# First chunk of a fused attention and feed-forward kernel: keys stored by key tile, roots on GpSimd in pairs, four row tiles side by side, last tile by halves

## Chip, cores and metric

One Trainium2 chip, 8 cores, each with 4096 of the 32768 rows. The time is that of the slowest core in device microseconds; before the change the median of 3 runs was 1268.85 us (1267.53 to 1271.22).

## What is computed

```python
# x: (4, 8192, 1024) float32; key_param_tokens, value_param_tokens: (4096, 1024)
def attn(inputs):
    scores = jnp.einsum('bld,sd->bls', inputs, key_param_tokens)
    g = jax.nn.gelu(scores, approximate=False)
    l2 = jnp.linalg.norm(g, axis=-1, keepdims=True)
    w = g / l2 * jnp.sqrt(g.shape[-1])
    return jnp.einsum('bls,sv->blv', w, value_param_tokens)

def ffn(x):                       # x_prev: the row before, zeros for the first
    xr = mu_r * x + (1.0 - mu_r) * x_prev
    xk = mu_k * x + (1.0 - mu_k) * x_prev
    r = sigmoid(einsum('btc,dc->btd', xr, W_r))
    k = einsum('btc,dc->btd', xk, W_k)
    return r * einsum('btc,dc->btd', square(relu(k)), W_v)

x = x + layernorm(attn(layernorm(x)))
x = x + layernorm(ffn(layernorm(x)))
```

## The kernel before

A core's rows go through the attention in nine chunks of three or four tiles of 128 rows. For each chunk TensorE makes all 32 score blocks (128 keys x up to 512 rows), ScalarE applies GELU, DVE squares and sums, and then TensorE multiplies with V, tile by tile. K and V are loaded once, cast to bf16, as eight blocks each (K0 to K7, V0 to V7, four key tiles a block), issued by GpSimd in that order. In the first chunk tiles 0 to 2 are therefore multiplied side by side as the V blocks land, and tile 3 follows alone; the first four tiles are normalised by DVE and ScalarE and transposed on TensorE. A tile's output is drained by DVE (statistics), GpSimd (root) and ScalarE (scaled rows), and chunk 1's scores wait until tiles 0 and 1 are drained. Then the feed-forward part runs in eight chunks of four tiles; its last tile is gated by DVE, rooted by GpSimd, scaled by ScalarE, added by GpSimd and stored.

Of the kernel before, what the change touches and what calls it, by code (L numbers as in the profile page):

```python
# [12 lines left out]
D = 1024  # L13
# [12 lines left out]
HV = 4  # L26
# [21 lines left out]
def halo_keys(c, w):  # L48
    if not HALO <= c <= HV:
        return []  # L50
    o = 9 * (c - HALO)
    first, last = ((o, o + 5), (o + 5, o + 7), (o + 7, o + 9))[w]
    return range(first, min(last, NSB))
# [5 lines left out]
def build_program():  # L59
# [31 lines left out]
    with ExitStack() as ctx:  # L91
# [6 lines left out]
        def ps(c, name, shape, dtype):  # L98
# [6 lines left out]
        s_k = [sem(f"ld_k{j}") for j in range(8)]  # L105
        s_v = [sem(f"ld_v{j}") for j in range(8)]
# [12 lines left out]
                                  sem("out_var"))  # L119
        s_half, s_root = sem("minus_half"), sem("pool_step")  # L120
# [3 lines left out]
        s_y, s_yst = sem("gated"), sem("out_scale")  # L124
        s_hg, s_hsum, s_hhl, s_hl2 = (sem("halo_g"), sem("halo_sum"), sem("halo_hilo"),
# [18 lines left out]
        half = sb(ctx, "half", [128, 1], F32)  # L144
# [25 lines left out]
        with ExitStack() as ectx:  # L170

            ps_e = ps(ectx, "ps_e", [128, 1024], F32)


        SIDE = 3
# [7 lines left out]
        FIRST_ORDER = [2, 0, 3, 1]  # L183
# [7 lines left out]
        def attn_bank(n):  # L191
            return (ps_o[1], ps_e)[n] if n < 2 else ps_o[n % 2]
# [27 lines left out]
        def sp_program():  # L220
            sp.dma_start(out=xr[0], in_=xin[0:128, :]).then_inc(s_xr[0], 16)
            sp.dma_start(out=yb[0], in_=xin[256:384, :]).then_inc(s_x0[0], 16)
            sp.dma_start(out=mur_sb, in_=mur).then_inc(s_mur, 16)
# [60 lines left out]
            sp.wait_ge(s_k[0], 16)  # L284
            for i in range(2):
                load_xa(1, i)
            for i in range(2, N1[1]):
                sp.wait_ge(s_n0, 2)
                sp.dma_start(out=yb[i - 2], in_=rows(1, i)).then_inc(s_x0[i - 2], 16)
# [57 lines left out]
            for c in range(BCH):  # L347
                if c + 2 < BCH:
                    sp.wait_ge(s_mix, 16 * (c + 1))
                    load_lnT(c + 2)  # L350
                for t in range(4):
                    u = 4 * c + t
                    if u + 3 < 32:
                        if u >= 1:
                            sp.wait_ge(s_ost[(u - 1) % 4], 16 * ((u - 1) // 4 + 1))
                        load_x1(u + 3)
                    sp.wait_ge(s_out, u + 1)
                    sp.dma_start(out=out[u * 128:(u + 1) * 128, :], in_=x1b[u % 4]
                                 ).then_inc(s_ost[u % 4], 16)
# [3 lines left out]
        def pool_program():  # L363
# [26 lines left out]
            def root(st, done, mask=None):  # L390
                nonlocal roots
                r, b = st[:, 20:21], st[:, 21:22]
                pool.tensor_tensor(out=r, in0=st[:, 14:15], in1=half, op=ALU.pow  # L393
# [39 lines left out]
            for c in range(NCH):  # L433
                if c > 0:
# [12 lines left out]
                if c == 0:  # L447
                    for i in range(N1[1]):
                        ln1_root(1, i)
                    attn_root(0, 0)  # L450
                    residual(0)
                    attn_root(0, 1)
                    residual(1)
                    ln2_root(0, 0)
                    attn_root(0, 2)
                    residual(2)
                    ln2_root(0, 1)
                    continue
# [11 lines left out]
            for u in range(32):  # L470
                out_root(u)
                pool.wait_ge(s_x1b[u % 4], 16 * (u // 4 + 1))
# [4 lines left out]
        def pe_program():  # L477

            def transpose_first(i):
                if i >= 2:  # L480
                    pe.wait_ge(s_n0, i - 1)
                else:
                    pe.wait_ge(s_n1, i + 1)
# [15 lines left out]
            def scores(c, s):  # L499
                use = c * (NSB + 1) + s  # L500
                if c == 0 and s % 4 == 0:
# [39 lines left out]
            def values(c, w, keys):  # L541
# [3 lines left out]
                for s in keys:  # L545
                    if s == (8 if c == 0 else 28) and w == 0:
# [14 lines left out]
            for i in FIRST_ORDER:  # L561
                transpose_first(i)
            for c in range(NCH):
# [29 lines left out]
            for c in range(BCH):  # L593
# [15 lines left out]
                for t in range(4):  # L609
# [14 lines left out]
                    if u >= 2:  # L624
                        pe.wait_ge(s_y, u - 1)
                    for di in range(8):
# [9 lines left out]
        def act_program():  # L636

            def first_rows(i):
                act.wait_ge(s_ln0, 1)
                act.activation(out=lnb0[i], in_=x0[i], func=AF.Identity,  # L640
                               bias=st0[:, 24 * i + 21:24 * i + 22],
                               scale=st0[:, 24 * i + 20:24 * i + 21]).then_inc(s_n1, 1)
# [36 lines left out]
            act.dma_start(out=xr[1], in_=xin[128:256, :]).then_inc(s_xr[1], 16)  # L679
            act.dma_start(out=yb[1], in_=xin[384:512, :]).then_inc(s_x0[1], 16)  # L680
            act.wait_ge(s_ones, 1)
            act.activation(out=warm, in_=ones[:, 0:2], func=AF.Gelu).then_inc(s_warm, 1)
            for i in range(2):
                first_rows(i)
            for c in range(NCH):
                for s in range(NSB):
# [9 lines left out]
                    if c > 0 and s == (5 if c == 1 else 4):  # L696
                        attn_rows(c - 1, TILES[c - 1] - 1)
                    if c == 1 and s == 8:
# [3 lines left out]
                    if c > 0 and s == 13:  # L702
# [3 lines left out]
                if c == 0:  # L706
# [5 lines left out]
                    attn_rows(0, 2)  # L712
                    ln2_rows(0, 1)
# [44 lines left out]
            ffn_rows(31)  # L758

        def dve_program():  # L760
# [14 lines left out]
            def first_stats():  # L775
                for i, landed in enumerate((s_xr[0], s_xr[1], s_x0[0], s_x0[1])):
                    dve.wait_ge(landed, 16)
                    moments(st0[:, 24 * i:24 * i + 24], x0[i])
                col = st0.rearrange("p (t k) -> p t k", k=24)
                m, q, v, sh, y0 = [col[:, :, k:k + 1] for k in (12, 13, 14, 15, 16)]  # L780
                a, y1, a2, r, b = [col[:, :, k:k + 1] for k in (17, 18, 19, 20, 21)]
                stepped(dve.tensor_scalar(out=v, in0=q, scalar1=EPS, scalar2=256.0,
                                          op0=ALU.add, op1=ALU.mult))
                stepped(dve.tensor_scalar(out=sh.bitcast(I32), in0=v.bitcast(I32), scalar1=1,
                                          scalar2=None, op0=ALU.logical_shift_right))
                stepped(dve.tensor_scalar(out=y0.bitcast(I32), in0=sh.bitcast(I32),
                                          scalar1=-1.0, scalar2=float(MAGIC),
                                          op0=ALU.mult, op1=ALU.add))
                stepped(dve.tensor_tensor(out=a, in0=y0, in1=y0, op=ALU.mult))
                stepped(dve.tensor_tensor(out=a, in0=a, in1=v, op=ALU.mult))  # L790
                stepped(dve.scalar_tensor_tensor(out=y1, in0=a, scalar=-3.0, in1=y0,
                                                 op0=ALU.add, op1=ALU.mult))
                stepped(dve.tensor_tensor(out=a2, in0=y1, in1=y1, op=ALU.mult))
                stepped(dve.tensor_tensor(out=a2, in0=a2, in1=v, op=ALU.mult))
                stepped(dve.scalar_tensor_tensor(out=r, in0=a2, scalar=-12.0, in1=y1,
                                                 op0=ALU.add, op1=ALU.mult))
                dve.scalar_tensor_tensor(out=b, in0=m, scalar=-1.0, in1=r,
                                         op0=ALU.mult, op1=ALU.mult).then_inc(s_ln0, 1)
                dve.wait_ge(s_ln0, 1)
                for i in (2, 3):  # L800
                    dve.tensor_scalar(out=lnb0[i], in0=x0[i],
                                      scalar1=st0[:, 24 * i + 20:24 * i + 21],
                                      scalar2=st0[:, 24 * i + 21:24 * i + 22],
                                      op0=ALU.mult, op1=ALU.add).then_inc(s_n0, 1)

            def first_columns(i):
                dve.wait_ge(p_tr, FIRST_ORDER.index(i) + 1)
# [158 lines left out]
            for i in FIRST_ORDER:  # L966
                first_columns(i)
# [8 lines left out]
            for c in range(NCH):  # L976
                if c > 0:
                    attn_stats(c - 1, TILES[c - 1] - 1)
                if c == 1:
                    ln2_stats(0, 2)  # L980
                    ln2_stats(0, 3)
# [3 lines left out]
                for s in range(1, NSB):  # L985
# [3 lines left out]
                    if c > 1 and s == 6:  # L989
# [5 lines left out]
                if c == 0:  # L995
                    for i in range(N1[1]):
                        ln1_stats(1, i)
                    l2_rows(0)
# [3 lines left out]
                    attn_stats(0, 2)  # L1002
                    ln2_stats(0, 1)
                    continue
                for w in range(TILES[c]):
# [10 lines left out]
                    if w == 0:  # L1016
# [3 lines left out]
                        if c == HV:  # L1020
                            halo_hi_lo()
# [3 lines left out]
                    if w >= 1:  # L1025
                        ln2_stats(c, w - 1)
                        for s in halo_keys(c, w):
                            halo_sum(s)
            for c in range(BCH):
# [17 lines left out]
            gate(31)  # L1047
# [10 lines left out]
def _block_kT(kp):  # L1058
    kT = np.asarray(kp, dtype=np.float32).T
    return np.ascontiguousarray(  # L1060
        kT.reshape(8, 128, 8, 512).transpose(2, 1, 0, 3).reshape(1024, 4096))
# [41 lines left out]
```

## Time and profile before

| what | value |
|---|---|
| median of 3 runs | 1268.85 us |
| the profiled execution | 1265.8 us |
| span of its slowest core | 1264.7 us (all cores: 1260.0 to 1264.7) |
| TensorE busy | 1226.7 us, 97% |
| DVE, ScalarE, GpSimd busy | 63%, 33%, 25% |
| score matmuls, value matmuls | 446.4 us, 433.1 us |
| granted TensorE clock, mean over the core | 0.996 |

The span runs from the first to the last instruction of the slowest core. Busy shares are averages over stages; a DMA-issuing instruction does not count as busy, and the end of a matmul is modelled.

### The profile page before, as it was taken

The page shows a single profiled execution, that of the slowest core. Times are in us where ns is not written, and L with a number is a line of the kernel's source. Part 1 is how long each engine was busy: PE and PEld are TensorE (multiplying, and loading weights), DVE is VectorE, ACT ScalarE, POOL GpSimd, SP SyncE. Part 2 cuts the span into 40 slices and gives each one's busy share as a digit, 9 for nine tenths or more (in the row PEclk, how much of TensorE's full clock was granted, in tenths as well). Part 3 has the DMA queues.
Part 4 walks back from the last instruction along what each step waited for, and adds up shares of the span by engine and source line. Part 5 has one row for each costly group of instructions (what it writes and reads, how often), then busy time and mean ns, then how long its engine had stood idle before and what let it go on. Part 6 is the DMA issues. An engine that isn't in the chain of part 4 may idle for free.

```text
span 1264.7 us, 18811 instructions; the slowest of 8 cores (1260.0 to 1264.7 us)
## 1 busy us (share of the span) xinstructions
PE 1226.7 (97%) x5990; PEld 582.0 (46%) x5990; DVE 793.5 (63%) x1360; ACT 418.1 (33%) x579; POOL 318.2 (25%) x350
## 2 busy tenths in 40 slices
PE   3998999999999999999999999999999999999996
PEld 1443554554645544444444444444444444444442
DVE  4770397785876867843863674387357666665633
ACT  1330331422423324322322332231144344433442
POOL 3000403314123032032103102211324433443333
PEclk9999999999999999999999999999999999999998
DMA  8998513312224051243123203225963444434231
GB/s 179 194 172 147 168 33 82 119 34 86 82 59 134 9 118 50 84 101 125 42 51 110 99 10 100 92 77 82 202 176 130 136 128 120 139 129 120 87 129 67
DMA packets 95153, 132.86 MB, mean 105 GB/s; under 512 B 67520, under 2 KB 67520, under 8 KB 92240
## 3 DMA queue, kind: packets, MB, share of 16 engines
q1 hardware_dynamic: 91600, 107.54, 29.1%
q0 software_dynamic: 3168, 23.07, 10.9%
q8 instruction: 50, 0.82, 0.3%
q10 hardware_dynamic: 288, 1.05, 0.3%
q14 instruction: 47, 0.39, 0.1%
HBM read 96.48 MB, written 42.21 MB: 110 GB/s over the span
## 4 chain that ended last, share of the span: by engine, by line
PE 97%; DVE 1%; DMA 1%; issue 0%; another core or an unknown queue 0%; POOL 0%; ACT 0%; DVEq 0%; POOLq 0%; ACTq 0%
PE ps_s L506 35%; PE ps_o L553 34%; PE ps_v L630 9%; PE ps_k L600 9%; PE ps_r L615 9%; PE ps_e L553 1%; DMA xr<-xin 1%; DVE st L770 0%; DVE st L771 0%; PE ps_o L485 0%; POOL x1b L474 0%; ACT zb L726 0%; DVE zb L957 0%; ACT gT L693 0%
## 5 line engine op out<-in xcount | busy, mean ns | idle before, releaser
L506 PE MATMUL ps_s<-ln1T,K_sb 128*128 128x512 bf16 (+2 forms) x2304 | 446.4, 357 | 2.5 <-ACT gT L693 1.4
L553 PE MATMUL ps_o<-V_sb,gT 128*128 128x512 bf16 x1984 | 433.1, 379 | 4.5 <-DMA V_sb<-vv 3.4
L506 PEld LDWEIGHTS ps_s<-ln1T,K_sb 128*128 128x128 bf16 x2304 | 225.8, 98 | 222.0 <-issue 5.6
L553 PEld LDWEIGHTS ps_o<-V_sb,gT 128*128 128x128 bf16 x1984 | 193.3, 98 | 236.7 <-issue 5.7
L693 ACT ACTIVATE gT<-ps_s 128x512 bf16<-128x512 f32 (+2 forms) x288 | 158.3, 550 | 280.0 <-PE ps_s L506 279.8
L861 DVE TENSOR_TENSOR tmp<-gT 128x512 f32<-128x512 bf16 (+2 forms) x279 | 188.4, 676 | 71.5 <-ACT gT L693 56.0
L869 DVE TENSOR_TENSOR acc<-acc,tmp 128x512 f32<-128x512 f32 (+2 forms) x279 | 177.0, 634 | 0.9
L393 POOL TENSOR_TENSOR st<-st,half 128x1 f32<-128x1 f32 x62 | 44.3, 715 | 429.4 <-DVE st L823 339.2
L630 PE MATMUL ps_v<-Wv_sb,kaT 128*128 128x512 bf16 x512 | 115.7, 379 | 0.0
L615 PE MATMUL ps_r<-Wr_sb,xrT 128*128 128x512 bf16 x512 | 115.7, 379 | 0.0
L600 PE MATMUL ps_k<-xkT,Wk_sb 128*128 128x512 bf16 x512 | 111.8, 379 | 0.0
L957 DVE SCALAR_TENSOR_TENSOR zb<-tb,ps_v 128x1024 f32<-128x1024 f32 x32 | 39.1, 1221 | 108.1 <-PE ps_v L630 108.1
L384 POOL TENSOR_TENSOR yb<-yb,xr 128x1024 f32<-128x1024 f32 x33 | 78.3, 2372 | 67.4 <-ACT yb L665 67.2
L474 POOL TENSOR_TENSOR x1b<-x1b,zb 128x1024 f32<-128x1024 f32 x32 | 76.3, 2386 | 61.7 <-ACT zb L726 61.7
L770 DVE BATCH_NORM_STATS2 st<-yb 128x6 f32<-128x512 f32 x37 | 25.6, 693 | 102.6 <-POOL yb L384 101.6
L665 ACT ACTIVATE yb<-ps_o,stp 128x1024 f32<-128x1024 f32 x32 | 38.6, 1205 | 145.3 <-POOL stp L401 145.2
L770 DVE BATCH_NORM_STATS2 stp<-ps_o 128x6 f32<-128x512 f32 x32 | 22.4, 699 | 97.0 <-PE ps_o L553 96.2
L676 ACT ACTIVATE ln2b<-yb,st 128x1024 bf16<-128x1024 f32 x33 | 40.9, 1239 | 120.8 <-POOL st L401 120.8
L615 PEld LDWEIGHTS ps_r<-Wr_sb,xrT 128*128 128x128 bf16 x512 | 50.1, 98 | 60.4
L630 PEld LDWEIGHTS ps_v<-Wv_sb,kaT 128*128 128x128 bf16 x512 | 50.1, 98 | 60.4
L600 PEld LDWEIGHTS ps_k<-xkT,Wk_sb 128*128 128x128 bf16 x512 | 50.0, 98 | 60.5 <-issue 0.3
L754 ACT ACTIVATE tb<-ps_r 128x1024 f32<-128x1024 f32 x32 | 32.8, 1025 | 124.6 <-PE ps_r L615 124.6
(94 smaller groups left out, 691.2 us busy)
## 6 DMA issues: line engine op xcount, KB each, us to landing
x1s<-yb SPq DMA_DIRECT2D x32, 512.0 KB, 3.0
x1b<-x1s SPq DMA_DIRECT2D x32, 512.0 KB, 3.2
out<-x1b SPq DMA_DIRECT2D x32, 512.0 KB, 2.7
xr<-xin SPq DMA_DIRECT2D x31, 512.0 KB, 4.9
xa<-xin SPq DMA_DIRECT2D x27, 512.0 KB, 5.8
ln2d<-ln2b SPq DMA_DIRECT2D x33, 256.0 KB, 2.2
K_sb<-kT POOLq DMA_DIRECT2D x8, 1024.0 KB, 35.3
V_sb<-vv POOLq DMA_DIRECT2D x8, 1024.0 KB, 82.6
```

What stands on the lines that cost most here:

```text
L384: pool.tensor_tensor(out=yb[n % 2], in0=yb[n % 2], in1=xr[n % 2], op=ALU.add).then_inc(s_x1, 1)
L393: pool.tensor_tensor(out=r, in0=st[:, 14:15], in1=half, op=ALU.pow).then_inc(s_root, 1)
L474: pool.tensor_tensor(out=x1b[u % 4], in0=x1b[u % 4], in1=zb[u % 2], op=ALU.add).then_inc(s_out, 1)
L506: i = pe.matmul(ps_s[use % 3][:, 0:COLS[c]], K_sb[:, o + d * 512:o + d * 512 + 128], ln1T[:, d * 512:d * 512 + COLS[c]], start=(d == 0), s ...
L553: i = pe.matmul(bank[:, h * 512:(h + 1) * 512], gT[:, s * 512 + o:s * 512 + o + 128], V_sb[:, s * D + h * 512:s * D + (h + 1) * 512], star ...
L600: i = pe.matmul(ps_k[use % 2], Wk_sb[:, ci * D + d * 128:ci * D + (d + 1) * 128], xkT[c % 2][:, ci, :], start=(ci == 0), stop=(ci == 7))
L615: i = pe.matmul(ps_r[:, h * 512:(h + 1) * 512], xrT[c % 2][:, ci, t * 128:(t + 1) * 128], Wr_sb[:, ci * D + h * 512:ci * D + (h + 1) * 512 ...
L630: i = pe.matmul(ps_v[u % 2][:, h * 512:(h + 1) * 512], kaT[:, di, t * 128:(t + 1) * 128], Wv_sb[:, di * D + h * 512:di * D + (h + 1) * 512 ...
L693: act.activation(out=gT[:, s * 512:s * 512 + COLS[c]], in_=ps_s[use % 3][:, 0:COLS[c]], func=AF.Gelu).then_inc(s_gel, 1)
L770: stepped(dve.bn_stats(st[:, 0:6], src[:, 0:512]))
L861: dve.tensor_tensor(out=to[:, 0:R], in0=g, in1=g, op=ALU.mult).then_inc(s_mul, 1)
L869: dve.tensor_tensor(out=acc[:, 0:R], in0=acc[:, 0:R], in1=tmp[s % 2][:, 0:R], op=ALU.add).then_inc(s_acc, 1)
```

## The change

K is laid out by key tile, so that one key tile is one contiguous piece, and K0 is loaded in four parts. The four first row loads are all issued by SyncE. The first chunk's reciprocal roots are taken on GpSimd, tiles 0 and 1 together and tiles 2 and 3 together; K1 to K3 are issued between the two, the other blocks after them. ScalarE scales tiles 0, 1 and 3, DVE tile 2, and the transposes go in the order 0, 1, 2, 3. All four tiles of chunk 0 are multiplied side by side; tiles 0 and 1 use the PSUM banks of the score ring, tile 1 starts one V block late, and the drains of tile 2 and 3 lie in chunk 1. The last feed-forward tile is multiplied, gated, scaled, added and stored by halves of 512 columns. The sums for the halo row are spread over other key ranges.

```diff
@@ roots of the first chunk, GpSimd
-            for j in range(8):
+            def first_roots(p):
+                pool.wait_ge(s_v0, p + 1)
+                col = st0.rearrange("p (t k) -> p t k", k=24)[:, 2 * p:2 * p + 2, :]
+                pool.tensor_tensor(out=col[:, :, 20:21], in0=col[:, :, 14:15],
+                                   in1=half.rearrange("p (t k) -> p t k", k=1), op=ALU.pow
+                                   ).then_inc(s_pow0, 1)
+                pool.wait_ge(s_pow0, p + 1)
+                for i in (2 * p, 2 * p + 1):
+                    pool.tensor_scalar(out=st0[:, 24 * i + 21:24 * i + 22],
...
+                                       op0=ALU.mult, op1=ALU.mult).then_inc(s_ln0, 1)
...
+            for s in range(4):
+                pool.dma_start(out=K_sb[:, s * 1024:(s + 1) * 1024],
+                               in_=kT[0:128, s * 1024:(s + 1) * 1024]).then_inc(s_k0[s], 16)
+            pool.wait_ge(s_half, 1)
+            first_roots(0)
+            for j in range(1, 4):
+                load_K(j)
+            first_roots(1)
+            for j in range(4, 8):
+                load_K(j)
@@ scores, TensorE
-                o = (s // 4) * 4096 + (s % 4) * 128
+                o = s * 1024
...
-                                  K_sb[:, o + d * 512:o + d * 512 + 128],
+                                  K_sb[:, o + d * 128:o + d * 128 + 128],
@@ values of chunk 0, TensorE
                     for j in range(6):
-                        for w in range(SIDE):
+                        for w in (0, 2, 3):
                             values(0, w, range(4 * j, 4 * j + 4))
-                    for w in range(SIDE):
+                        if j == 0:
+                            square_sums(0)
+                            continue
+                        if j == 1:
+                            pe.wait_ge(s_l2, 1)
+                            values(0, 1, range(4))
+                        values(0, 1, range(4 * j, 4 * j + 4))
+                    for w in range(4):
                         values(0, w, range(24, NSB))
-                    pe.wait_ge(s_yat, 1)
-                    values(0, 3, range(NSB))
                     continue
@@ statistics of the first chunk, DVE
                 for i, landed in enumerate((s_xr[0], s_xr[1], s_x0[0], s_x0[1])):
                     dve.wait_ge(landed, 16)
                     moments(st0[:, 24 * i:24 * i + 24], x0[i])
+                    if i % 2:
+                        dve.tensor_scalar(out=col[:, i - 1:i + 1, 14:15],
+                                          in0=col[:, i - 1:i + 1, 13:14], scalar1=EPS,
+                                          scalar2=None, op0=ALU.add).then_inc(s_v0, 1)
-                stepped(dve.tensor_scalar(out=v, in0=q, scalar1=EPS, scalar2=256.0,
-                                          op0=ALU.add, op1=ALU.mult))
...
@@ last tile, DVE
-            gate(31)
+            for h in range(2):
+                cols = slice(h * 512, (h + 1) * 512)
+                dve.wait_ge(p_v, 32 + h)
+                stepped(dve.scalar_tensor_tensor(out=zb[1][:, cols], in0=tb[1][:, cols],
+                                                 scalar=1.0, in1=ps_v[1][:, cols],
+                                                 op0=ALU.add, op1=ALU.mult))
+                stepped(dve.bn_stats(st[:, 6 * h:6 * h + 6], zb[1][:, cols]))
...
+            dve.scalar_tensor_tensor(out=x1b[3][:, 512:1024], in0=zb[1][:, 512:1024],
+                                     scalar=st[:, 20:21], in1=x1b[3][:, 512:1024],
+                                     op0=ALU.mult, op1=ALU.add).then_inc(s_last1, 1)
+            dve.wait_ge(s_z, 32)
+            dve.tensor_tensor(out=x1b[3][:, 0:512], in0=x1b[3][:, 0:512], in1=zb[1][:, 0:512],
+                              op=ALU.add).then_inc(s_out, 1)
@@ last tile, ScalarE
-            ffn_rows(31)
+            act.activation(out=zb[1][:, 0:512], in_=zb[1][:, 0:512], func=AF.Identity,
+                           bias=st[:, 21:22], scale=st[:, 20:21]).then_inc(s_z, 1)
+            act.wait_ge(s_last1, 1)
+            act.activation(out=x1b[3][:, 512:1024], in_=x1b[3][:, 512:1024], func=AF.Identity,
+                           bias=st[:, 21:22]).then_inc(s_last2, 1)
+            act.wait_ge(s_last2, 1)
+            act.dma_start(out=out[31 * 128:, 512:1024], in_=x1b[3][:, 512:1024]
+                          ).then_inc(s_end, 16)
```

## Rows read from the trace of the kernel before

**Rows 1.** Timeline of the first 32 us: start, duration (us), engine, line, tiles.
```profile
8.02 0.69 DVE L770 BATCH_NORM_STATS2 st<-xr 128x6 f32<-128x512 f32 x1 [8.02 <-DMA xr<-xin]
...
18.73 1.54 DVE L801 TENSOR_SCALAR ln2b<-yb,st 128x1024 bf16<-128x1024 f32 x2
...
19.81 0.82 SPq L237 DMA_DIRECT2D xa<-xin  x2
...
24.35 7.85 PE L506 MATMUL ps_s<-ln1T,K_sb 128*128 128x512 bf16 x27 [1.09 <-DVE ln1T L808]
```

**Rows 2.** Chain of waits, first chunk's values: start, duration (us), what ran.
```profile
112.39 3.45 PE ps_o L553 x16
115.84 3.18 another core or an unknown queue
```

**Rows 3.** Timeline of the last tile.
```profile
1253.63 1.22 DVE L957 SCALAR_TENSOR_TENSOR zb<-tb,ps_v 128x1024 f32<-128x1024 f32 x1 [3.52 <-PE ps_v L630]
...
1259.62 2.34 POOL L474 TENSOR_TENSOR x1b<-x1b,zb 128x1024 f32<-128x1024 f32 x1 [1.49 <-ACT zb L726]
```

More of the change, by code:

```diff
@@ L50, in halo_keys @@
         return []
-    o = 9 * (c - HALO)
-    first, last = ((o, o + 5), (o + 5, o + 7), (o + 7, o + 9))[w]
-    return range(first, min(last, NSB))
+    o = 8 * (c - HALO)
+    return (range(o, o + 5), range(o + 5, o + 8), ())[w]
 LPAD = 16
@@ L105, in build_program @@
         s_k = [sem(f"ld_k{j}") for j in range(8)]
+        s_k0 = [sem(f"ld_k0_{s}") for s in range(4)]
         s_v = [sem(f"ld_v{j}") for j in range(8)]
@@ L119, in build_program @@
                                   sem("out_var"))
+        s_v0, s_pow0, s_n3 = sem("first_var"), sem("first_pow"), sem("first_rows_3")
         s_half, s_root = sem("minus_half"), sem("pool_step")
@@ L124, in build_program @@
         s_y, s_yst = sem("gated"), sem("out_scale")
+        s_last1, s_last2, s_end = sem("last_scaled"), sem("last_rows"), sem("st_last")
         s_hg, s_hsum, s_hhl, s_hl2 = (sem("halo_g"), sem("halo_sum"), sem("halo_hilo"),
@@ L143, in build_program @@
         sto = [sb(ctx, f"sto_{i}", [128, 24], F32) for i in range(2)]
-        half = sb(ctx, "half", [128, 1], F32)
+        half = sb(ctx, "half", [128, 2], F32)
         l2e = sb(ctx, "l2e", [128, 5], F32)
@@ L170, in build_program @@
         with ExitStack() as ectx:
-            ps_e = ps(ectx, "ps_e", [128, 1024], F32)
-        SIDE = 3
+            ps_e = [ps(ectx, f"ps_e{i}", [128, 1024], F32) for i in range(2)]
         x0 = [xr[0], xr[1], yb[0], yb[1]]
@@ L191, in attn_bank @@
         def attn_bank(n):
-            return (ps_o[1], ps_e)[n] if n < 2 else ps_o[n % 2]
+            return ps_e[n] if n < 2 else ps_o[n % 2]
         with ExitStack() as bctx:
@@ L221, in sp_program @@
             sp.dma_start(out=xr[0], in_=xin[0:128, :]).then_inc(s_xr[0], 16)
+            sp.dma_start(out=xr[1], in_=xin[128:256, :]).then_inc(s_xr[1], 16)
             sp.dma_start(out=yb[0], in_=xin[256:384, :]).then_inc(s_x0[0], 16)
+            sp.dma_start(out=yb[1], in_=xin[384:512, :]).then_inc(s_x0[1], 16)
             sp.dma_start(out=mur_sb, in_=mur).then_inc(s_mur, 16)
@@ L282, in load_lnT @@
                                        ).then_inc(s_lnT[c % 2], 16)
-            sp.wait_ge(s_k[0], 16)
+            sp.wait_ge(s_k0[3], 16)
             for i in range(2):
@@ L287, in sp_program @@
             for i in range(2, N1[1]):
-                sp.wait_ge(s_n0, 2)
+                if i == 2:
+                    sp.wait_ge(s_n0, 1)
+                else:
+                    sp.wait_ge(s_n3, 1)
                 sp.dma_start(out=yb[i - 2], in_=rows(1, i)).then_inc(s_x0[i - 2], 16)
@@ L357, in sp_program @@
                     sp.wait_ge(s_out, u + 1)
-                    sp.dma_start(out=out[u * 128:(u + 1) * 128, :], in_=x1b[u % 4]
+                    cols = slice(0, D if u < 31 else 512)
+                    sp.dma_start(out=out[u * 128:(u + 1) * 128, cols], in_=x1b[u % 4][:, cols]
                                  ).then_inc(s_ost[u % 4], 16)
@@ L373, in pool_program, with load_K @@
             pool.wait_ge(s_xr[1], 16)
-            for j in range(8):
+            def first_roots(p):
[7 more added lines that the diff above has]
+                    pool.tensor_scalar(out=st0[:, 24 * i + 21:24 * i + 22],
+                                       in0=st0[:, 24 * i + 12:24 * i + 13],
+                                       scalar1=st0[:, 24 * i + 20:24 * i + 21], scalar2=-1.0,
+                                       op0=ALU.mult, op1=ALU.mult).then_inc(s_ln0, 1)
+            def load_K(j):
                 pool.dma_start(out=K_sb[:, j * 4096:(j + 1) * 4096],
                                in_=kT[j * 128:(j + 1) * 128, :]).then_inc(s_k[j], 16)
+            for s in range(4):
[8 more added lines that the diff above has]
+                load_K(j)
             for j in range(8):
@@ L392, in root @@
                 r, b = st[:, 20:21], st[:, 21:22]
-                pool.tensor_tensor(out=r, in0=st[:, 14:15], in1=half, op=ALU.pow
+                pool.tensor_tensor(out=r, in0=st[:, 14:15], in1=half[:, 0:1], op=ALU.pow
                                    ).then_inc(s_root, 1)
@@ L433, in pool_program @@
             for c in range(NCH):
+                if c == 1:
+                    attn_root(0, 2)
+                    residual(2)
+                    ln2_root(0, 1)
                 if c > 0:
@@ L471, in pool_program @@
                 out_root(u)
+                if u == 31:
+                    continue
                 pool.wait_ge(s_x1b[u % 4], 16 * (u // 4 + 1))
@@ L479, in transpose_first @@
             def transpose_first(i):
-                if i >= 2:
-                    pe.wait_ge(s_n0, i - 1)
+                if i == 3:
+                    pe.wait_ge(s_n3, 1)
+                elif i == 2:
+                    pe.wait_ge(s_n0, 1)
                 else:
@@ L500, in scores @@
                 use = c * (NSB + 1) + s
-                if c == 0 and s % 4 == 0:
+                if c == 0 and s < 4:
+                    pe.wait_ge(s_k0[s], 16)
+                elif c == 0 and s % 4 == 0:
                     pe.wait_ge(s_k[s // 4], 16)
                 ring_free(use)
-                o = (s // 4) * 4096 + (s % 4) * 128
+                o = s * 1024
                 for d in range(8):
                     i = pe.matmul(ps_s[use % 3][:, 0:COLS[c]],
-                                  K_sb[:, o + d * 512:o + d * 512 + 128],
+                                  K_sb[:, o + d * 128:o + d * 128 + 128],
                                   ln1T[:, d * 512:d * 512 + COLS[c]],
@@ L545, in values @@
                 for s in keys:
-                    if s == (8 if c == 0 else 28) and w == 0:
+                    if s == 28 and w == 0 and c > 0:
                         square_sums(c)
@@ L560, in pe_program @@
             pe.wait_ge(s_ones, 1)
-            for i in FIRST_ORDER:
+            for i in range(4):
                 transpose_first(i)
@@ L575, in pe_program @@
                     for j in range(6):
-                        for w in range(SIDE):
+                        for w in (0, 2, 3):
                             values(0, w, range(4 * j, 4 * j + 4))
-                    for w in range(SIDE):
+                        if j == 0:
+                            square_sums(0)
+                            continue
+                        if j == 1:
[3 more added lines that the diff above has]
+                    for w in range(4):
                         values(0, w, range(24, NSB))
-                    pe.wait_ge(s_yat, 1)
-                    values(0, 3, range(NSB))
                     continue
@@ L625, in pe_program @@
                         pe.wait_ge(s_y, u - 1)
+                    if u == 31:
+                        for h in range(2):
+                            for di in range(8):
+                                i = pe.matmul(ps_v[1][:, h * 512:(h + 1) * 512],
+                                              kaT[:, di, t * 128:(t + 1) * 128],
+                                              Wv_sb[:, di * D + h * 512:di * D + (h + 1) * 512],
+                                              start=(di == 0), stop=(di == 7))
+                            i.then_inc(p_v, 1)
+                        continue
                     for di in range(8):
@@ L638, in first_rows @@
             def first_rows(i):
-                act.wait_ge(s_ln0, 1)
+                act.wait_ge(s_ln0, i + 1)
                 act.activation(out=lnb0[i], in_=x0[i], func=AF.Identity,
                                bias=st0[:, 24 * i + 21:24 * i + 22],
-                               scale=st0[:, 24 * i + 20:24 * i + 21]).then_inc(s_n1, 1)
+                               scale=st0[:, 24 * i + 20:24 * i + 21]
+                               ).then_inc(s_n3 if i == 3 else s_n1, 1)
             def ln1_rows(c, i):
@@ L677, in ln2_rows @@
                                bias=st[:, 21:22], scale=st[:, 20:21]).then_inc(s_n2, 1)
-            act.dma_start(out=xr[1], in_=xin[128:256, :]).then_inc(s_xr[1], 16)
-            act.dma_start(out=yb[1], in_=xin[384:512, :]).then_inc(s_x0[1], 16)
             act.wait_ge(s_ones, 1)
             act.activation(out=warm, in_=ones[:, 0:2], func=AF.Gelu).then_inc(s_warm, 1)
-            for i in range(2):
+            for i in (0, 1, 3):
                 first_rows(i)
@@ L695, in act_program @@
                                    ).then_inc(s_gel, 1)
-                    if c > 0 and s == (5 if c == 1 else 4):
+                    if c == 1 and s == 3:
+                        attn_rows(0, 2)
+                    if c == 1 and s == 6:
+                        ln2_rows(0, 1)
+                    if c > 0 and s == (7 if c == 1 else 4):
                         attn_rows(c - 1, TILES[c - 1] - 1)
-                    if c == 1 and s == 8:
+                    if c == 1 and s == 10:
                         ln2_rows(0, 2)
@@ L701, in act_program @@
                         attn_rows(HV, TILES[HV])
-                    if c > 0 and s == 13:
+                    if c > 0 and s == (20 if c == 1 else 13):
                         ln2_rows(c - 1, TILES[c - 1] - 1)
@@ L757, in act_program @@
                         ffn_rows(u - 1)
-            ffn_rows(31)
+            st = sto[1]
+            act.wait_ge(s_yst, 32)
+            act.activation(out=zb[1][:, 0:512], in_=zb[1][:, 0:512], func=AF.Identity,
[6 more added lines that the diff above has]
+                          ).then_inc(s_end, 16)
+            act.wait_ge(s_end, 16)
         def dve_program():
@@ L775, in first_stats @@
             def first_stats():
+                col = st0.rearrange("p (t k) -> p t k", k=24)
                 for i, landed in enumerate((s_xr[0], s_xr[1], s_x0[0], s_x0[1])):
@@ L786, in first_stats @@
[L786 to L804, printed above, removed]
+                    if i % 2:
+                        dve.tensor_scalar(out=col[:, i - 1:i + 1, 14:15],
+                                          in0=col[:, i - 1:i + 1, 13:14], scalar1=EPS,
+                                          scalar2=None, op0=ALU.add).then_inc(s_v0, 1)
@@ L806, in first_columns, with first_rows_dve @@
+            def first_rows_dve():
+                dve.wait_ge(s_ln0, 3)
+                dve.tensor_scalar(out=lnb0[2], in0=x0[2], scalar1=st0[:, 68:69],
+                                  scalar2=st0[:, 69:70], op0=ALU.mult, op1=ALU.add
+                                  ).then_inc(s_n0, 1)
             def first_columns(i):
-                dve.wait_ge(p_tr, FIRST_ORDER.index(i) + 1)
+                dve.wait_ge(p_tr, i + 1)
                 dve.tensor_copy(out=ln1T.rearrange("p (d k) -> p d k", k=512)
@@ L965, in dve_program @@
             first_stats()
-            for i in FIRST_ORDER:
-                first_columns(i)
+            first_columns(0)
+            first_columns(1)
+            first_rows_dve()
+            first_columns(2)
+            first_columns(3)
             dve.wait_ge(s_mur, 16)
@@ L976, in dve_program @@
             for c in range(NCH):
+                if c == 1:
+                    attn_stats(0, 2)
+                    ln2_stats(0, 1)
                 if c > 0:
@@ L988, in dve_program @@
                         add(c, s - 1)
-                    if c > 1 and s == 6:
+                    if c > 0 and s == 6:
                         ln2_stats(c - 1, TILES[c - 1] - 1)
@@ L995, in dve_program @@
                 if c == 0:
+                    l2_rows(0)
                     for i in range(N1[1]):
                         ln1_stats(1, i)
-                    l2_rows(0)
                     attn_stats(0, 0)
@@ L1028, in dve_program @@
                             halo_sum(s)
+                        if c == HV and w == 1:
+                            halo_hi_lo()
             for c in range(BCH):
@@ L1046, in dve_program @@
                             mix(c + 1, m)
-            gate(31)
+            st = sto[1]
+            dve.wait_ge(s_tanh, 32)
+            dve.wait_ge(s_out, 30)
+            for h in range(2):
+                cols = slice(h * 512, (h + 1) * 512)
[4 more added lines that the diff above has]
+                stepped(dve.bn_stats(st[:, 6 * h:6 * h + 6], zb[1][:, cols]))
+            stepped(dve.bn_aggr(st[:, 12:14], st[:, 0:12]))
+            dve.tensor_scalar(out=st[:, 14:15], in0=st[:, 13:14], scalar1=4 * EPS,
+                              scalar2=None, op0=ALU.add).then_inc(s_vy, 1)
+            dve.wait_ge(s_x1b[3], 16 * 8)
+            dve.wait_ge(s_yst, 32)
+            dve.scalar_tensor_tensor(out=x1b[3][:, 512:1024], in0=zb[1][:, 512:1024],
[4 more added lines that the diff above has]
+                              op=ALU.add).then_inc(s_out, 1)
         pool_program()
@@ L1060, in _block_kT @@
     return np.ascontiguousarray(
-        kT.reshape(8, 128, 8, 512).transpose(2, 1, 0, 3).reshape(1024, 4096))
+        kT.reshape(8, 128, 8, 4, 128).transpose(2, 1, 3, 0, 4).reshape(1024, 4096))
 def _block_v(v):
```

16 lines of the change are left out of this document (removed).

## Prediction

> TensorE bounds this kernel: it is busy for 97% of the span, and nearly every piece of the chain of waits is one of its matmul groups. The change leaves its matmuls as they are, so it can win only where TensorE stands still or has not begun: the head, the seam in the first chunk, and the tail.
>
> Head: DVE takes statistics of all four tiles and their roots in one go from 8.02, no row is scaled before 18.73, and the first score starts at 24.35 [rows 1]. Now tiles 0 and 1 get roots on GpSimd and are scaled and transposed while tiles 2 and 3 are still measured, and the ten small DVE root steps vanish. By the same durations I put the first score near 20, a gain of about 4.5 us. The first key block has landed at 19.81 [rows 1], as one load; in four parts its first tile comes earlier.
>
> Seam: TensorE stands 3.2 us for the last V block, which lands at 119.0 [rows 2]. From 19.8 to 119.0 fifteen blocks land, 6.6 us each. Four tiles side by side use a block in two times 3.45 us, 6.9 us, which is slower than the loads; starting earlier, TensorE would want the last V block near 121. The stop goes, with the slow matmuls behind it: about 4 us. Against this, chunk 1 now follows at once on the drain of tiles 0 and 1; I allow 1 us.
>
> Tail: from the gate at 1253.63 to the end of the last sum at 1261.96, 8.3 us [rows 3] shrink by about 3.5 us, since the gate and both passes over the rows are done by halves, on two engines.
>
> Sum: 4.5 + 4 - 1 + 3.5 = 11 us off 1268.85, so 1257.5 us.
>
> Strongest way to the other side: GpSimd, in order, issues key blocks 1 to 3 only behind the first roots and the rest behind the second; if the loads run dry there, V comes 8 us late and TensorE gives the head and the seam back, the drain of tile 1 adds 5 us, and the kernel ends near 1270 us.
>
> I predict 1257.5 us, 1253 to 1263, faster 0.93, within 0.3% 0.04, slower 0.03.

## The result and the profile after

The changed kernel took 1262.64 us (median of 4 runs, 1261.95 to 1263.62) beside 1268.7 us for the kernel before on the same chip: ratio 0.9953, interval 0.994 to 0.9966, a gain of 6.1 us where 11 us were forecast. Ratios and times here leave out runs in which one die was over 1% slower than the other.

The profiled execution: 1261.95 us; span of the slowest core (now core 7) 1260.7 us, all cores 1254.0 to 1260.7; TensorE busy 1233.5 us, 98%, that is 6.8 us more than on the slowest core before (core 3) for the same 5990 matmuls. That surplus is the first sign that something slowed the matmuls themselves. The mean granted clock is 0.994 to 0.998 on cores 0 to 3 and 0.992 on cores 4 to 7; before, all cores had 0.995 to 0.997.

The timeline of the changed kernel's first 36 us, core 7, answers to [rows 1]: statistics, scaling and the first score all come earlier.

```profile
5.63 0.69 DVE L836 BATCH_NORM_STATS2 st<-xr 128x6 f32<-128x512 f32 x1 [5.63 <-DMA xr<-xin]
...
12.19 2.37 ACT L694 ACTIVATE ln1b<-xr,st 128x1024 bf16<-128x1024 f32 x2 [8.70 <-POOL st L388]
...
16.44 0.82 DVE L854 TENSOR_SCALAR ln2b<-yb,st 128x1024 bf16<-128x1024 f32 x1
...
20.35 15.99 PE L543 MATMUL ps_s<-ln1T,K_sb 128*128 128x512 bf16 x59 [1.08 <-DVE ln1T L860]
...
20.85 1.05 SPq L238 DMA_DIRECT2D xa<-xin  x2
```

The first score starts at 20.35; the issue at 20.85 marks the last part of K0 landed. The chain of waits of the same core through the values of chunk 0 answers to [rows 2]: groups of 3.45 us touch, and no V load stands between them.

```profile
113.38 3.45 PE ps_o L590 x16
116.83 3.45 PE ps_e L590 x16
120.29 3.45 PE ps_o L590 x16
123.74 5.19 PE ps_e L590 x24
```

The timeline of the last tile answers to [rows 3]: from the last gate to the end of the last sum 4.9 us (1252.94 to 1257.83) in place of 8.3.

```profile
1252.94 0.69 DVE L1109 SCALAR_TENSOR_TENSOR zb<-tb,ps_v 128x512 f32<-128x512 f32 x1 [0.24 <-PE ps_v L674]
...
1257.14 0.69 DVE L1122 TENSOR_TENSOR x1b<-x1b,zb 128x512 f32<-128x512 f32 x1
1257.88 0.39 ACTq L822 DMA_DIRECT2D out<-x1b  x1
```

So all three gains are there where they were sought. To see what became of them, the span of each core is cut at TensorE's own marks, and the stretches averaged over the eight cores (worked out from the TensorE timeline of every core in both profiles):

| stretch, us | before | after | difference |
|---|---|---|---|
| to the first score | 23.79 | 20.19 | -3.60 |
| scores of chunk 0 | 56.84 | 60.34 | +3.50 |
| from there to the first score of chunk 1 | 60.89 | 56.59 | -4.30 |
| chunks 1 to 4 | 335.45 | 338.42 | +2.97 |
| chunk 5 to the last matmul | 774.52 | 775.01 | +0.49 |
| after the last matmul | 11.35 | 7.91 | -3.44 |
| span | 1262.84 | 1258.46 | -4.38 |

(The kernel before was profiled at 1265.8 us, below the median of its timed runs, so the spans differ by less than the medians.) On the mean of the cores the head's 3.6 us are gone by the end of the very next stretch: the first scores end at 80.6 us before and 80.5 us after.

Three things lengthen that stretch. The first and largest is the granted clock. These are windows of TensorE on core 7, before and then after: window, busy time with the matmuls that ran in it, granted clock, DMA share, GB/s.

```profile
30.00:40.00 10.00, 10.00 (x48) 1.00 1.03 207
...
60.00:70.00 10.00, 10.00 (x48) 1.00 1.02 174
```

```profile
30.00:40.00 10.00, 10.00 (x41) 0.85 1.03 202
32.00:36.00 4.00, 4.00 (x17) 0.81 0.98 187
40.00:50.00 10.00, 10.00 (x46) 0.95 1.03 208
50.00:60.00 10.00, 10.00 (x46) 0.95 1.01 190
60.00:70.00 10.00, 10.00 (x43) 0.88 1.01 172
70.00:80.00 10.00, 10.00 (x45) 0.94 1.01 175
```

Core 7 is never idle there, but runs 41 to 46 matmuls in 10 us in place of 48. The clock is 0.81 in four stretches of 5 to 8 us, as from 32 to 36 us, and 1.00 between them; before it stood at the 2.4 GHz level throughout. Cores 2 to 7 have 15 to 26 us at 0.81 in their first scores, cores 0 and 1 none. At 0.81 a core loses 0.19 us in every us, which makes 2.8 to 4.8 us on those six cores and 2.9 us on the mean of all eight.

The second is the start itself. The first matmuls of the scores run at half pace, about 0.4 us each: core 7 runs 12 in the first 4.65 us and 25 in the 5 us behind them. After the change all eight cores begin so, for 2.9 to 5.5 us; before, six cores did, for 3.3 to 4.7 us, and cores 2 and 5 ran at full pace from the first score. On the mean this costs 0.5 us more.

```profile
20.35:25.00 4.65, 4.65 (x12) 1.00 1.00 155
25.00:30.00 5.00, 5.00 (x25) 1.00 0.97 204
```

(The trace has no record of the clock before 25.0 us on this core, and the view prints 1.00 there.)

The third is K. Core 1, at 1.00, waits for a block once, for 0.56 us; this is its chain of waits:

```profile
15.35 34.20 DMA K_sb<-kT
49.80 27.84 PE ps_s L543 x128
```

The load that lands at 49.55 is K4. K0 had landed by 19.4 on that core, so four blocks took about 7.5 us each, where TensorE uses one in 32 matmuls, 6.9 us. The DMA engines are full there (share 1.0). Core 0 stands 0.9 us for the same block, the other cores 0.2 us at most: 0.2 us on the mean. So 2.9, 0.5 and 0.2 us add up to the 3.5 us within 0.1, and most of it is the clock. On cores 0 and 1, which kept 1.00, the first scores end 3.1 and 2.9 us sooner than before, so most of the head's gain is still there; on cores 5 and 7 they end 3.1 and 1.7 us later.

The other loss is in chunks 1 to 4. The timeline of core 0 at the start of chunk 2, with the end of chunk 1's scores (first value matmul) and the end of the sums of squares on DVE, first before, then after:

```profile
182.84 12.25 PE L553 MATMUL ps_o<-V_sb,gT 128*128 128x512 bf16 x56
...
191.24 0.36 DVE L875 CAST tmp<-acc 128x386 bf16<-128x386 f32 x1
...
229.94 3.25 PE L506 MATMUL ps_s<-ln1T,K_sb 128*128 128x384 bf16 x19 [1.39 <-ACT gT L693]
```

```profile
138.89 1.24 ACT L731 ACTIVATE ln2b<-yb,st 128x1024 bf16<-128x1024 f32 x1 [3.59 <-POOL st L431]
...
140.65 1.63 PE L543 MATMUL ps_s<-ln1T,K_sb 128*128 128x386 bf16 x9 [0.59 <-ACT gT L746]
...
178.54 12.25 PE L590 MATMUL ps_o<-V_sb,gT 128*128 128x512 bf16 x56
...
188.37 0.36 DVE L927 CAST tmp<-acc 128x386 bf16<-128x386 f32 x1
...
220.18 4.06 PE L543 MATMUL ps_s<-ln1T,K_sb 128*128 128x384 bf16 x24
...
226.81 2.62 PE L543 MATMUL ps_s<-ln1T,K_sb 128*128 128x384 bf16 x8 [2.56 <-ACT gT L746]
```

DVE finishes chunk 1's sums 9.8 us after its scores in place of 8.4, and the wait for GELU grows from 1.39 to 2.56 us. Behind it eight matmuls take 2.62 us, 0.33 us each, where the 24 ahead of it took 0.17 us each: the granted clock there is 0.52, its 1.2 GHz level, for about 3.4 us in all.

The cores do not all lose the same. Core 1 has both waits and no slow matmuls, and its chunks 1 to 4 take 1.93 us longer than before: 0.75 us in chunk 1, where ScalarE is still at tile 0's rows and TensorE now waits 0.59 us for GELU (first two rows of the second view, core 0), and 1.18 us behind it. Cores 0, 2 and 3 lose 1.7 us more at the 1.2 GHz level. Cores 4 to 7 wait only 1.2 us at chunk 2 and have no stretch at that level, but run at 0.81 from about 153 to 161 us and from 239 to 245 us; they lose 2.8 us in all. They also run at 0.81 for 5.1 to 5.5 us near 510 us, in chunk 5, which is the 0.49 us of the table's fifth row.

### The profile page after: what moved, and what is told of

Read it like the earlier page. It is cut to its first block, busy times and chain, and to the rows that moved or that the text cites. A ratio compares the mean times of both kernels' runs of the same rounds, so it can differ in the third digit from the quotient of the medians.

```text
span 1260.7 us, 18822 instructions; the slowest of 8 cores (1254.0 to 1260.7 us)
## 1 busy us (share of the span) xinstructions
PE 1233.5 (98%) x5990; PEld 583.4 (46%) x5990; DVE 793.9 (63%) x1354; ACT 418.1 (33%) x581; POOL 320.0 (25%) x358
## 4 chain that ended last, share of the span: by engine, by line
PE 97%; POOL 1%; issue 1%; DMA 1%; ACT 0%; DVE 0%; SPq 0%; POOLq 0%; DVEq 0%; ACTq 0%
PE ps_s L543 36%; PE ps_o L590 32%; PE ps_k L644 9%; PE ps_r L659 9%; PE ps_v L684 8%; PE ps_e L590 2%; DMA xr<-xin 1%; PE ps_v L674 0%; POOL yb L414 0%; PE ps_o L520 0%; ACT yb L720 0%; POOL K_sb L398 0%; ACT gT L746 0%; ACT ln1b L694 0%; POOL stp L423 0%
## 5 line engine op out<-in xcount | busy, mean ns | idle before, releaser
L543 PE MATMUL ps_s<-ln1T,K_sb 128*128 128x512 bf16 (+2 forms) x2304 | 454.7, 361 | 2.9 <-ACT gT L746 1.8
L590 PE MATMUL ps_o<-V_sb,gT 128*128 128x512 bf16 x1920 | 418.1, 379 | 0.0
L590 PEld LDWEIGHTS ps_o<-V_sb,gT 128*128 128x128 bf16 x1920 | 187.2, 98 | 224.3
L684 PE MATMUL ps_v<-Wv_sb,kaT 128*128 128x512 bf16 x496 | 112.1, 379 | 0.0
L423 POOL TENSOR_TENSOR stp<-stp,half 128x1 f32<-128x1 f32 x33 | 20.3, 617 | 182.3 <-DVE stp L886 182.3
```

What stands on the lines that cost most here:

```text
L423: pool.tensor_tensor(out=r, in0=st[:, 14:15], in1=half[:, 0:1], op=ALU.pow).then_inc(s_root, 1)
L543: i = pe.matmul(ps_s[use % 3][:, 0:COLS[c]], K_sb[:, o + d * 128:o + d * 128 + 128], ln1T[:, d * 512:d * 512 + COLS[c]], start=(d == 0), s ...
L590: i = pe.matmul(bank[:, h * 512:(h + 1) * 512], gT[:, s * 512 + o:s * 512 + o + 128], V_sb[:, s * D + h * 512:s * D + (h + 1) * 512], star ...
L684: i = pe.matmul(ps_v[u % 2][:, h * 512:(h + 1) * 512], kaT[:, di, t * 128:(t + 1) * 128], Wv_sb[:, di * D + h * 512:di * D + (h + 1) * 512 ...
```

## Experiments

The runs came in two sets: the first four kernels on one chip, the last three on another, each with runs of the kernel before beside them. Whether one of the two is the chip of the first comparison is not recorded, so kernels are compared within a set, or by their ratios.

### The head put back

```diff
-            sp.dma_start(out=xr[1], in_=xin[128:256, :]).then_inc(s_xr[1], 16)
+            act.dma_start(out=xr[1], in_=xin[128:256, :]).then_inc(s_xr[1], 16)
...
-            first_roots(0)
-            for j in range(1, 4):
-                load_K(j)
-            first_roots(1)
-            for j in range(4, 8):
+            for j in range(8):
                 load_K(j)
...
-                if c == 0 and s < 4:
-                    pe.wait_ge(s_k0[s], 16)
-                elif c == 0 and s % 4 == 0:
+                if c == 0 and s % 4 == 0:
```

> The changed kernel with the head of before (row loads on two queues, roots of all four tiles on DVE, K in eight whole loads); K by key tiles, the seam and the tail stay as changed. Theory (the early head brings on the lower granted clock that takes the head's gain back): first score near 24 us, die 1's mean clock back from 0.992 to about 0.996, its first 256 score matmuls back from 61-62 us to about 57 us, time 1260 to 1263 us, so the same as the changed kernel. Rival (the lower clock has nothing to do with the head): clock stays 0.992, the scores stay at 61-62 us, time 1266 to 1267 us.

Measured: ratio 0.994 (0.9923 to 0.9957), 1262.27 us beside 1269.5 for the kernel before. First score at 24.4 us, scores of chunk 0 56.5 us, with clock 1.00 in all of their windows, and one wait behind a block of K, 0.7 us on core 4. Without the new head the gain over the kernel before is as large as the change's own was on its chip. All of the theory's numbers came out, but the changed kernel itself was not run in this set, so that does not yet tell what the early head loses time to.

### The head alone on the kernel before

```diff
-            for j in range(8):
-                pool.dma_start(out=K_sb[:, j * 4096:(j + 1) * 4096],
+            first_roots(0)
+            for j in range(1, 4):
+                load_K(j)
+            first_roots(1)
+            for j in range(4, 8):
+                load_K(j)
...
-                o = (s // 4) * 4096 + (s % 4) * 128
+                o = s * 1024
```

> The kernel before with the new head and the K layout alone; three tiles side by side and the old tail stay. Theory: first score near 20.3 us, clock of die 1 near 0.992, scores near 61-62 us there, time 1267 to 1270 us, so the head alone brings nothing. Rival (the lower clock comes of the rest of the change): clock 0.996, the scores end 3 to 4 us earlier, time 1264 to 1265.5 us, with V waited for longer than before taking part of that back.

Measured: ratio 1.0004 (0.9993 to 1.0015): nothing, as expected, but not for the reason expected. The clock stayed at 1.00 through the first scores on all cores. The first score came at 20.2 us, and its stretch took 59.6 us in place of 56.8 (first comparison), 1.8 us of it idle behind blocks of K; then the values of chunk 0 took 66.2 us in place of 60.9. The waits of TensorE, core 0 (total, times, longest):

```profile
PE ps_o L587 <- DMA V_sb<-vv: 6.9, 4, 3.5
PE ps_s L540 <- ACT gT L726: 2.2, 2, 1.4
PE ps_s L540 <- DMA K_sb<-kT: 1.9, 2, 1.7
```

With three tiles side by side, everything won at the start is waited out at K and V. The clock theory falls as the general cause: at full clock the gain is lost too, here because V's blocks come no sooner.

### The old layout of K in the changed kernel

```diff
-                o = s * 1024
+                o = (s // 4) * 4096 + (s % 4) * 128
...
-                                  K_sb[:, o + d * 128:o + d * 128 + 128],
+                                  K_sb[:, o + d * 512:o + d * 512 + 128],
```

> The changed kernel with K laid out in blocks of 512 keys as before; the first block still comes in four loads, and the first score waits for all four. Theory (the layout is not what lowers the clock): first score near 21 us, clock of die 1 0.992, time 1262 to 1264 us. Rival (reading K by key tiles lowers the clock): clock 0.996, scores near 57.5 us on die 1, time 1257 to 1260 us.

Measured: ratio 0.9928 (0.9909 to 0.9948), 1260.4 to 1261.0 us, between what the two sides expected. First score at 20.8 us, clock 1.00, scores of chunk 0 59.4 us. By the clock the rival would be right, but the head alone, with K by key tiles, had full clock on this chip too, so the layout isn't shown to lower it. Inside the first scores every core stands for 0.2 to 2.0 us, 1.3 us on the mean, each time 0.2 to 0.3 us behind the landing of a K block (the profile puts some of it down to GELU). This is the worst, core 5, where 2.0 of the 3.9 us lie ahead of the first score:

```profile
PE ps_s L544 <- DMA K_sb<-kT: 3.9, 3, 2.0
```

Beside the run with the head put back (same chip, seam and tail, first score at 24.4 us) the early start is worth 1.9 us here (1262.27 against 1260.36), not the 3.65 us by which it is earlier. Its first scores take 2.85 us longer: 1.2 us more of standing for K, and about 1.3 us because all eight cores begin at half pace, for 4.7 us on the mean, where four of the eight did with the head put back.

### The first score 4.3 us later

```diff
             first_columns(3)
+            for k in range(5):
+                dve.wait_ge(s_evt, 4 + k)
+                first_columns(3)
...
-                    pe.wait_ge(s_evt, NT[0])
+                    pe.wait_ge(s_evt, NT[0] + 5)
```

> The changed kernel; DVE repeats its last copy of transposed columns five times, so the first score starts about 4.3 us later, near 24.6 us, and nothing else is changed. Theory in its strict form (it is the early start itself): clock of die 1 back to about 0.996, scores back to about 57.5 us, so the end of the scores stays near 82 us and the time at 1261 to 1264 us. Rival (not the time of the start): clock stays 0.992, scores stay at 61-62 us, time 1266 to 1268 us.

Measured: ratio 0.9944 (0.9925 to 0.9964), 1262.53 us: with the head's gain thrown away the ratio stays between the two that the changed kernel itself has, 0.9953 in the first comparison and 0.9936 in the next set. The timeline of core 7 shows the start:

```profile
24.40 5.94 PE L543 MATMUL ps_s<-ln1T,K_sb 128*128 128x512 bf16 x19 [5.41 <-DVE ln1T L860]
```

Scores of chunk 0 57.2 us, no wait for K on any core, clock 1.00. That agrees with the clock theory and with K's arrival alike; the next set was to part them.

### Row loads of chunk 1 held back

```diff
-            sp.wait_ge(s_k0[3], 16)
+            sp.wait_ge(s_k[7], 16)
             for i in range(2):
                 load_xa(1, i)
```

> The changed kernel; the four row loads of chunk 1 (2 MB) wait for K7 instead of K0, so nothing but K and V is moved while the first scores run. At the 190 GB/s moved there, 2 MB is about 11 us of loading. Theory (at full clock the K blocks' arrival ends the first scores, whatever their start): the waits for K vanish, the first scores run from about 20.3 to about 77.5 us on cores with a granted clock of 1.00, 2 to 4 us sooner than unheld, and the time is 1.5 to 3 us below that of the unchanged copy in this set. Cores with a clock of 0.81 to 0.95 there show no gain. Rival (the head's gain is lost elsewhere): waits for K stay or the scores end at 79 to 82 us as before, time within 0.5 us of the copy, or above it if V comes late.

### The changed kernel again

> The changed kernel itself, on the chip of this set. If the clock of 0.81 to 0.95 in the first chunk belongs to the chip of the first comparison: all cores at 0.995 to 0.998, waits for K of 1 to 3 us in the first chunk on most cores, time 1260.5 to 1262.5 us. If it belongs to the kernel: die means near 0.992, first scores of 61 to 62 us there, time 1262 to 1263.5 us.

Measured, of the two: the copy 0.9936 (0.9922 to 0.9951), 1258.87 us beside 1267.34; with the rows held 0.9931 (0.9916 to 0.9946), 1258.62 us. Both times of the copy's own expectation were too long. The copy has waits for K on cores 1 to 3 only, 0.3 to 0.7 us in all; held, K4 lands 5.3 us sooner on the mean and there is none. But that gains 0.25 us, inside the spread: core 7 with the rows held still shows

```profile
30.00:40.00 10.00, 10.00 (x42) 0.86 1.02 176
40.00:50.00 10.00, 10.00 (x41) 0.85 1.02 168
50.00:60.00 10.00, 10.00 (x48) 1.00 1.02 170
```

and its scores of chunk 0 take 59.1 us on average (the copy: 59.6). In this set the lower clock, more than K, takes the head's gain, above all on cores 4 to 7: each of them runs 15 us of its first scores at 0.81, which is 2.8 us lost, while the copy's waits for K are 0.3 us on the mean. So the lower clock is not a matter of the first comparison alone. My expectation of 1.5 to 3 us for the held rows fell, because the waits they remove were that small. What they are worth at full clock stays untested: with the rows held, cores 0 to 3 too had 4.5 to 4.7 us at 0.81.

### The halo row's sums on their old key ranges

```diff
-    o = 8 * (c - HALO)
-    return (range(o, o + 5), range(o + 5, o + 8), ())[w]
+    o = 9 * (c - HALO)
+    first, last = ((o, o + 5), (o + 5, o + 7), (o + 7, o + 9))[w]
+    return range(first, min(last, NSB))
```

> The changed kernel with the halo row's sums on the key ranges of before (5, 2 and 2 a chunk in place of 5, 3 and none). Theory (the third sum in the second window holds DVE, and so the drain, 1.3 us longer at the end of chunk 1): the wait for GELU at the start of chunk 2 falls from 2.6 to about 1.3 us, with no slow matmuls behind it, so chunks 2 to 4 take 252 to 253 us in place of 254.85, and the time is 1.3 to 2.8 us below that of the unchanged copy in this set. Rival (the wait comes of the drains of tiles 2 and 3 moved into chunk 1): wait and time unchanged within 0.5 us.

Measured: ratio 0.9935 (0.9915 to 0.9955), like the copy. Core 0 waits as long as ever at the start of chunk 2:

```profile
187.54 0.36 DVE L928 CAST tmp<-acc 128x386 bf16<-128x386 f32 x1
...
221.70 1.50 POOL L424 TENSOR_TENSOR st<-st,half 128x1 f32<-128x1 f32 x1 [2.38 <-DVE st L897]
...
226.23 3.28 PE L544 MATMUL ps_s<-ln1T,K_sb 128*128 128x384 bf16 x10 [2.82 <-ACT gT L747]
```

The theory falls. DVE is as late as in the changed kernel (9.84 us after the scores' end at 177.70), and the sum taken out of the second window runs in the third, where GpSimd's root takes 1.50 us beside it in place of 0.55. What is left is the rival: chunks 1 to 4 took 335.4 us with the old seam and old halo ranges (the head alone), 337.8 with the new seam and old ranges, 338.0 with both new (the copy); on the cores without slow matmuls at the start of chunk 2 the last two are 337.6 and 337.3 to 337.4.

## Why the forecast had the direction right and about half of the gain

**Main cause.** The kernel gained 6.1 us (1268.7 to 1262.64, ratio 0.9953) through two of its parts: four tiles side by side no longer stop for the last V block (-4.30 us from the end of the first scores to chunk 1, mean of the cores), and the last tile by halves ends 3.44 us sooner. Chunks 1 to 4, which follow the new seam, give 2.97 us of that back. The new head gains nothing on the mean in this comparison: TensorE starts 3.60 us earlier, and the first chunk's scores take 3.50 us longer, 2.9 us of it because six cores run 15 to 26 us of them at a granted clock of 0.81. The direct evidence on the head: put alone on the old kernel it gave a ratio of 1.0004; with the old head put back into the changed kernel the ratio was 0.994, with the start delayed by 4.3 us 0.9944, and the changed kernel itself has 0.9953 and, run again later, 0.9936. The seam and the tail were not run alone; their shares are read from the stretches.

**TensorE bounds the kernel, so only head, seam and tail can win:** right; the sum of the stretches accounts for the whole difference of the spans.

**Head, 4.5 us:** the start itself was nearly right (23.79 to 20.19, 3.6 us). What failed is the step that carried this gain unchanged to the end of the sum: "Sum: 4.5 + 4 - 1 + 3.5". It took for granted that the scores behind an earlier start run at the old pace. In this comparison they did not, for three reasons that add up to the 3.50 us within 0.1: the clock of 0.81 on cores 2 to 7 (2.9 us), a longer run of matmuls at half pace at the start (0.5 us), and waits for K (0.2 us). Cores 0 and 1 kept a clock of 1.00, and their first scores ended 3.1 and 2.9 us sooner than before.

K matters more where the clock stays up. I had looked at when the first K block and the last V block land and spread the rest evenly, 6.6 us a block, which is faster than TensorE's 6.9. But the early K blocks come slower: K4 landed at 49.55 us on a core where K0 had landed by 19.4, 7.5 us each, with the DMA engines full. On a chip where the clock stayed at 1.00, the first scores took 59.4 to 59.6 us from two early starts, 1.3 to 1.8 us of it standing behind K, and 56.5 to 57.2 us from two late ones, with next to none. Part of the rest is the half pace of the first matmuls, which lasted 4.0 to 4.7 us on the mean with the early starts and 2.0 to 3.7 us with the late ones. Removing the waits alone does not bring the gain where the clock falls: with the row loads that share the DMA engines held back there was no wait for K, but the clock was still 0.85 on core 7 from 40 to 50 us, and the time was 1258.62 us beside 1258.87.

The head is not worth quite nothing everywhere: where the clock stayed at 1.00, the changed kernel with the old layout of K and the early start took 1260.4 to 1261.0 us, and with the old head 1261.4 to 1262.5 us.

**Seam, 4 us:** right, 4.30 us, and by the mechanism named: four tiles use a V block in 6.9 us, so V lands ahead, and TensorE never waited for it. From the end of the first scores to chunk 1 a core takes 56.5 us at full clock, where before they took from 58.1 to 63.5 us depending on when V came.

**1 us allowed for the drain:** right for the place it was meant for, and the next place was missed. In chunk 1, which needs the banks of tiles 0 and 1, every core loses about 0.75 us at full clock: ScalarE is still at those tiles, and TensorE waits 0.59 us for GELU. But the drains of tiles 2 and 3 now lie in chunk 1 as well; DVE ends that chunk's sums of squares 9.8 us behind the scores in place of 8.4, the next drains slip with it, and ScalarE, which works in order, comes to the first GELU of chunk 2 late: on cores 0 to 3 a wait of 2.6 us in place of 1.4. On three of them a stretch of 3.4 us at 1.2 GHz follows, in which eight matmuls take 2.62 us, about twice the usual 0.17 us each; that costs 1.7 us more. Cores 4 to 7 wait 1.2 us there, but lose time to two stretches at 0.81. The mean of all this is the 2.97 us. The new ranges of the halo sums, my first suspect, are not it: with the old ranges the wait was 2.82 us and the time unchanged, and with the old seam, under the new head, chunks 1 to 4 took 335.4 us as before. So the loss at full clock comes with the new seam; that the late DVE is the link is read from the traces, and no run removed it alone.

**Tail, 3.5 us:** right, 3.44 us.

**The sum and the range:** 1268.85 less 11 is 1257.85, not 1257.5, which changes nothing here. The measured 1262.64 us lies only 0.4 us inside the stated range of 1253 to 1263 us. Two terms of the sum failed, the head by nearly all of its 4.5 us and the drain by 2 us, and nothing in the prediction foresaw either loss or widened the range for it; that it held is luck.

**The strongest way to the other side,** K's issue held up behind the roots on GpSimd until V comes 8 us late: did not happen. TensorE never waited for V, and GpSimd had issued K4 to K7 by 17.9 us (core 7).

**What stays open** is what lowers the clock to 0.81. It fell in the first chunk, with the early start, on two of three occasions, the first comparison and one of the two later sets of runs. In the other set, on another chip, it stayed at 1.00 with the early start too, so the early start is not sufficient. Whether it is needed was not shown: apart from the kernel before, no late start was run on the two occasions on which the clock fell. Nor is the fall bound to the first chunk: on cores 4 to 7 of the first comparison it came again near 153, 239 and 510 us.

## What to carry to other kernels

When a change starts the bottleneck engine earlier in a stretch that also streams its operands, check the arrival of every block against the new start, not the first and the last: the gain ends where the engine overtakes the stream. Before a wait is blamed, count the matmuls in windows of that stretch and read the granted clock beside them; here that was the larger loss. Split the span at marks of the bottleneck engine and compare stretch by stretch; a gain that vanishes in the next stretch shows at once, where the total hides it. And price a drain moved off one seam by what it delays in the next: an engine that works in order passes a lag on, here 1.4 us.

## What was not expected of the hardware

A busy TensorE at a granted clock between its two levels. On core 7 of the changed kernel, with no idle time since its first score, windows of 30 to 40 us and 60 to 70 us show 0.85 and 0.88; they mix stretches at 0.81 with stretches at 1.00. All eight cores run the same dense matmuls later, in chunks 6 to 8, at 1.00. The Trainium skill, page "TensorE: Matmul & The Clock Gate", section "Seeing it yourself", tells of a peak-current limiter that takes a whole die to 13/16 of 2.4 GHz; 13/16 is 0.8125, which agrees with the 0.81. That the whole die falls does not: cores 0 and 1 kept 1.00 while 2 and 3, on the same die, ran at 0.81 for 15 us. And the Trainium skill's advice there to reckon with 1.95 GHz for sustained work on all cores is not what the profiled runs show: the changed kernel's mean clock is 0.992 or more on every core, over a span that is 98% matmuls on the slowest.

GpSimd's root of one column took 0.55 us, and 1.50 us when it began beside a halo sum on DVE. The Trainium skill, page "SBUF — State Buffer", section "SBUF: two separate sides", says that DVE with two SBUF inputs and GpSimd take one shared pair of ports in turn, the loser blocked for the whole instruction; the halo sum has two such inputs and takes 1.33 us, and the 0.95 us more agrees with part of one being waited out.
